# Two mixture stages: weight parts made outside the routing, shared products placed among its steps

**Trace summary.** One profiled execution on the slowest core, in us unless ns is written; L12 is line 12 of the kernel. 1 busy time (PEld: TensorE's weight loads), 2 busy tenths in 40 slices (PEclk: granted clock), 3 DMA queues, 4 the chain that ended last, 5 costly groups with the idle time before them and its releaser, 6 DMA issues. The chain is left out here.

```text
span 1443.0 us, 19896 instructions
## 1 busy us (share of the span) xinstructions
PE 1035.2 (72%) x5294; PEld 621.2 (43%) x5294; DVE 1014.5 (70%) x1945; ACT 731.0 (51%) x1456; POOL 483.8 (34%) x515
## 2 busy tenths in 40 slices
PE   1728787873447994147999999999999826678830
PEld 0302222222236884035555555555554514567730
DVE  5489999997683553866878787777777275926646
ACT  2746554525712442332667667666767566234322
POOL 4046666673432443614010101101010033324444
PEclk9959999996756998556999999999999958779975
DMA  2000000008201335200000000000000071014434
GB/s 73 0 0 0 1 0 0 0 0 189 99 0 49 123 123 169 77 1 22 15 15 22 15 22 22 15 22 15 22 15 15 1 200 59 1 40 131 129 94 127
DMA packets 57410, 69.39 MB, mean 48 GB/s; under 512 B 9676, under 2 KB 46146, under 8 KB 57346
## 3 DMA queue, kind: packets, MB, share of 16 engines
q1 hardware_dynamic: 49762, 47.89, 11.6%
q0 software_dynamic: 7584, 20.72, 4.9%
HBM read 39.48 MB, written 20.71 MB: 42 GB/s over the span
## 5 line engine op out<-in xcount | busy, mean ns | idle before, releaser
L1749 DVE TENSOR_REDUCE mx<-PS 128x1 f32<-128x512 f32 x512 | 326.3, 684 | 101.1 <-PE PS L1627 98.4
L1726 ACT ACTIVATE probs<-PS 128x512 f32<-128x512 f32 x512 | 277.8, 602 | 131.3 <-PE PS L1636 127.9
L1636 PE MATMUL PS<-qT_max,kT 128*128 128x512 f32 x512 | 223.4, 442 | 2.9 <-ACT qT_max L1716 0.7
L1627 PE MATMUL PS<-kT,qT 128*128 128x512 f32 x512 | 197.2, 411 | 1.3 <-ACT qT L1711 0.9
L695 POOL TENSOR_TENSOR hC<-h,Cb 128x1024 f32<-128x1024 f32 x64 | 150.6, 2353 | 80.9 <-DVE h L675 79.3
L1636 PEld LDWEIGHTS PS<-qT_max,kT 128*128 128x128 f32 x512 | 95.6, 188 | 134.2 <-ACT probs L1726 113.2
L1647 PE MATMUL PS<-probs,v_rows 128*32 128x512 f32 x1024 | 136.4, 604 | 13.8 <-DVE o L1772 13.1
L569 PE MATMUL PS<-hC,ident 128*128 128x512 f32 x256 | 129.7, 630 | 22.3 <-POOL hC L695 21.8
L675 DVE TENSOR_TENSOR_SCAN h<-dA,PS 128x1024 f32<-128x1024 f32 x64 | 145.5, 2275 | 0.0
L185 PE MATMUL PS<-ident,YN 128*128 128x128 f32 x128 | 34.6, 448 | 131.8 <-ACT YN L251 131.8
L1380 POOL MEMSET q_rows<- 128x32 f32 x30 | 3.9, 128 | 329.4 <-PE PS L1594 329.4
(11 more groups left out here) (374 smaller groups left out, 2206.6 us busy)
## 6 DMA issues: line engine op xcount, KB each, us to landing
kT<-k_turned SPq DMA_DIRECT2D x128, 64.0 KB, 2.0
ys_silu<-ty_silu SPq DMA_DIRECT2D x47, 128.0 KB, 1.7
ys_gelu<-ty_gelu SPq DMA_DIRECT2D x47, 128.0 KB, 1.7
w_lo_raw<-in_L_ffn_w SPq DMA_DIRECT2D x2, 1408.0 KB
w_lo_raw<-in_L_ffn_w SPq DMA_DIRECT2D x1, 2816.0 KB
X<-in_L_attn_x SPq DMA_DIRECT2D x4, 512.0 KB, 5.2
x_silu<-X SPq DMA_DIRECT2D x1, 2048.0 KB, 14.8
xs_silu<-YN SPq DMA_DIRECT2D x1, 2048.0 KB, 12.2
```

The lines of the kernel that those rows point to most:

```text
L1627: pe.matmul(PS[:, (NX * p + c) % MB, :], QT[:, p, i * P:(i + 1) * P], KT[:, p, h, :], start=True, stop=True).then_inc(s_ps.handle, 1)
L1636: pe.matmul(PS[:, SB0 + (NX * p + n) % SB, :], KT[:, p, h, k * P:(k + 1) * P], QM[:, p, :], start=True, stop=True)\
L1726: act.activation(PT[:, (TB * p + k) % PB_, h, :], PS[:, SB0 + (NX * p + n) % SB, :], ACT.Exp, scale=float(HD) ** -0.5).then_inc(p_ready.ha ...
L1749: dve.tensor_reduce(mx[:, p, c:c + 1], PS[:, (NX * p + c) % MB, :], AX.X, ALU.max).then_inc(max_done.handle, 1)
```

**Starting point.**

| what | value |
|---|---|
| profiled execution, its own time | 1444.86 us |
| span of its trace | 1443.0 us |
| TensorE / VectorE / ScalarE / GpSimd busy | 1035.2 / 1014.5 / 731.0 / 483.8 us |
| boundary into "silu", first statistics to last low part | 327.8 to 364.6 us |
| "silu", gate split to first expert tile | 365.6 to 454.7 us |
| of it VectorE from the copy of the scores to the first MAX8 | 378.7 to 407.1 us |
| of it counts ready | 413.8 us |
| attention's main steps begin | 664.8 us |
| output projection (turn, split, `wo`) | 1137.8 to 1156.9 us |
| "gelu", gate split to first expert tile | 1194.2 to 1287.3 us |
| of it counts ready | 1241.7 us |
| high part of 128x2048 (ScalarE) / its low part (GpSimd) | 1.9 / 4.7 us |
| low part of 128x512 on VectorE | 0.65 us |

**Reference program.**

```python
x = x + _layernorm(_L0_attn_ref(_layernorm(x), ...))   # state-space scan
x = x + _layernorm(_L0_ffn_ref(_layernorm(x), ...))    # mixture "silu"
x = x + _layernorm(_L1_attn_ref(_layernorm(x), ...))   # 32 heads of size 8, 8 key heads
x = x + _layernorm(_L1_ffn_ref(_layernorm(x), ...))    # mixture "gelu"

# "silu": 16 experts 256 -> 176 -> 256, 1 shared expert, 2 of 16 chosen
shared = silu(xf @ sw1[0]) @ sw2[0]
scores = sigmoid(xf @ gate_w.T)                # 4 groups of 4; the best 2 groups stay
tw, ti = top_k(masked, 2)                      # tw is divided by its sum
out = shared + sum_e combine[:, e:e+1] * (silu(xf @ w1[e]) @ w2[e])

# "gelu": 16 experts 256 -> 128 -> 256 with a gate, 2 shared, 2 of 16 chosen
y = gelu(x @ g[e] + gb[e]) * (x @ w1[e] + b1[e]); y = y @ w2[e] + b2[e]
out = x + sum(shared y) + sum_e combine[e] * y[e]
```

**Modification.** High parts of the weights move out of the routing: for "silu" into the boundary ahead of it (`more_act`), for "gelu" into the output projection (up weights) and the boundary (down weights). Low parts in the mixtures are made by VectorE; those of the "gelu" up weights by GpSimd in the output projection. The "silu" down weights are loaded at the start of the program, the "gelu" up weights at the start of attention's main steps, ahead of the key placements on the same queue. `select` shrinks to 48 columns that the products read as broadcasts. `shared_up`, `shared_down`, `full` and `low` stand in another order.

```diff
+    w_hi2, w_lo, w_early, w_loaded = sem("m_w_hi2"), sem("w_lo"), sem("w_early"), sem("w_loaded")
+    def high_part(chunks, n):
+        raw, hi, lo = chunks[n]
+        act.activation(hi, raw, ACT.Copy).then_inc(w_hi2.handle, 1)
+    def low_part(eng, chunks, n):
+        raw, hi, lo = chunks[n]
+        eng.wait_ge(w_hi2.handle, w_hi2.at(n + 1))
+        eng.wait_ge(w_lo.handle, w_lo.at(n))
+        pool.tensor_tensor(lo, raw, hi.bitcast(F32), ALU.subtract).then_inc(w_lo.handle, 1)
...
@@ boundary, scalar
+                if more_act is not None:
+                    more_act(eng, -1)
...
+                        if more_act is not None:      # behind each "y out"
+                            more_act(eng, q)
...
@@ sparse_moe, tensor
                     shared_up(0)
-                    shared_up(1)
                     (scores turned)
+                    shared_up(1)
                     shared_up(2)
                     shared_up(3)
                     shared_down(0)
-                    shared_down(1)
                     (counts -> ranks)
-                    shared_up(4)
-                    shared_up(5)
-                    shared_down(2)
+                    shared_down(1)
+                    for u in range(4, NU8):
+                        shared_up(u)
                     (hots -> index)
-                    shared_up(6)
-                    shared_up(7)
+                    shared_down(2)
                     shared_down(3)
...
-                            pe.matmul(to, OH[:, g * P:(g + 1) * P], b1p[:, :], start=True, stop=False)
+                            pe.matmul(to, OH[:, g:g + 1].to_broadcast([3 * SLOT, P]), b1p[:, :], start=True, stop=False)
...
@@ sparse_moe, gpsimd
-                    for n in range(shared_first, len(chunks)):
-                        low_part(n)
@@ sparse_moe, vector
+                    low_parts(first_lows)        # ahead of the routing
...
                     low(7)
+                    low_parts(last_lows)
...
@@ "silu": high parts by stage of the boundary
+            for n in {-1: (0, 1, 2), 0: (3, 4), 1: (5, 6, 7), 2: (8, 9, 10)}.get(stage, ()):
+                high_part(chunks, n)
...
+        sparse_moe(..., 3, (0, 5, 6, 1, 2, 3, 4), (7, 8, 9, 10), chunks, ys0, xs0, in_x=True)
...
@@ attention, main steps, sync: ahead of the key placements
+                        eng.dma_start(UR0[:, 0:NE, h], rows_of("r", 0, 0, NE)).then_inc(w_early.handle, 16)
+                        eng.dma_start(UR0[:, NE:E1, h], rows_of("s", 0, 0, SH)).then_inc(w_early.handle, 16)
+                        eng.dma_start(UR1[:, :, h], rows_of("r", 1, 0, R1)).then_inc(w_early.handle, 16)
...
@@ output projection
+                    eng.wait_ge(w_early.handle, w_early.at(16 * 10))
                     for t in range(NT):
...
+                        if t < N_UP:                   # N_UP = 7
+                            high_part(chunks2, t)
...
+                @block.gpsimd
+                def _(eng):
+                    for n in range(N_UP):
+                        low_part(eng, chunks2, n)
...
@@ "gelu": down weights, by stage of the boundary
+            for n in {-1: (N_UP,), 0: (N_UP + 1,), 1: (N_UP + 2,)}.get(stage, ()):
+                high_part(chunks2, n)
```

More of the change, by code:

```diff
@@ L309, in transpose_y @@
         return make, half_bank
+    HALF = H0 // 2
+    W2_AT = 192000
+    W2L = over("w2_lo", [HALF, 2 * (NE + 1), D], F32R, W2_AT)
+    W2_raw = over("w2_lo_raw", [HALF, 2 * (NE + 1), D], F32, W2_AT)
     scan_yT = YN[:, :, :].rearrange("p (k t) d -> p k (t d)", k=KD)
@@ L973, in _ @@
                         eng.wait_ge(x_saved.handle, x_saved.at(16))
[L974 to L981, removed]
-                    evacuate(0)
[L983 to L988, removed]
-                    evacuate(1)
[L990 to L993, removed]
+                    for u in (0, 1):
+                        acting(u)
+                    for u in (0, 1):
+                        high(u)
+                    for u in (2, 3):
+                        acting(u)
+                    evacuate(0)
+                    for u in (2, 3):
+                        high(u)
+                    evacuate(1)
+                    for u in (4, 5):
+                        acting(u)
+                    for u in (4, 5):
+                        high(u)
+                    for u in (6, 7):
+                        acting(u)
                     evacuate(2)
[L995 to L998, removed]
+                    for u in (6, 7):
+                        high(u)
                     evacuate(3)
[L1000 to L1008, removed]
                     def x_high(g):
@@ L1096, in _, with low_parts @@
                     dve.tensor_tensor(gl[:, :, :], gw_, gh[:, :, :].bitcast(F32), ALU.subtract).then_inc(gate_split.handle, 1)
[L1097 to L1100, removed]
+                    def low_parts(order):
+                        for n in order:
+                            raw, hi, lo = chunks[n]
+                            eng.wait_ge(w_hi2.handle, w_hi2.at(n + 1))
+                            dve.tensor_tensor(lo, raw, hi.bitcast(F32), ALU.subtract).then_inc(w_lo.handle, 1)
+                    low_parts(first_lows)
                     if gelu:
@@ L1144, in _ @@
                     chain(ins)
[L1145 to L1148, removed]
+                    low(0)
+                    low(1)
                     chain(dve.tensor_copy(indexf[:, :, :], index[:, :, 0:2]))
@@ L1160, in _ @@
                     dve.tensor_tensor(wsel[:, :, :], top[:, :, 0:2], norm[:, :].unsqueeze(2).to_broadcast([P, NT, 2]), ALU.mult)
+                    full(2)
+                    full(3)
+                    low(2)
+                    low(3)
                     eng.wait_ge(ranks_ready.handle, ranks_ready.at(1))
@@ L1186, in _ @@
                         chain(dve.tensor_reduce(eidf[:, gs], cmp, AX.X, ALU.add))
-                    dve.tensor_scalar(eid[:, :], eidf[:, :], float(NE - 1), None, ALU.min).then_inc(dve_chain.handle, 1)
-                    eng.wait_ge(dve_chain.handle, dve_chain.next())
-                    ins = dve.tensor_scalar(eidf[:, :], eidf[:, :], float(NE - 1), const("expert_row"), ALU.min, ALU.is_equal)
+                    ins = dve.tensor_scalar(eid[:, :], eidf[:, :], float(NE - 1), None, ALU.min)
+                    if gelu:
+                        ins = dve.tensor_scalar(OH[:, :], eidf[0:3 * SLOT, :], float(NE - 1), const("expert_row", 3 * SLOT), ALU.min, ALU.is_equal)
                     ins.then_inc(experts_ready.handle, 1)
[L1191 to L1194, removed]
                     eng.wait_ge(scores_turned.handle, scores_turned.at(1))
@@ L1201, in _ @@
                     dve.tensor_tensor(one_g, one_g, const("v1").unsqueeze(2).to_broadcast([P, 2 * NT, NG_]), ALU.mult).then_inc(hots_ready.handle, 1)
+                    low(4)
+                    low(5)
                     eng.wait_ge(index_ps.handle, index_ps.at(1))
@@ L1245, in sparse_moe @@
         counts += [(x, NU8) for x in (g_psum, acted, hi_done, lo_done)]
-        counts += [(x, NU8 if gelu else 0) for x in (u_psum, full_done)] + [(select_ready, 1 if gelu else 0), (bias_built, 1 if gelu else 0)]
+        counts += [(x, NU8 if gelu else 0) for x in (u_psum, full_done)] + [(bias_built, 1 if gelu else 0)]
         counts += [(x, NT) for x in (down_psum, down_out)] + [(x, NB) for x in (score_psum, sigmoids)]
@@ L1288, in program @@
     with ExitStack() as s:
[L1289 removed]
         _, region = sb_base(s, "region0", [P, 3584])
         W1H, W2H = sb(s, "w1_hi", [P, KD, NE + 1, H0], F32R), sb(s, "w2_hi", [HALF, 2 * (NE + 1), D], F32R)
[L1292 removed]
+        W1L, W1_raw = sb_low(s, "w1_lo", [P, KD, NE + 1, H0])
         gate = sb(s, "gate_silu", [NE, D])
         xs0, ys0, x_kept = (nc.dram_tensor(f"{n}_silu", sh, F32, kind="Internal").ap() for n, sh in (("xs", (T, D)), ("ys", (NTILE * P, D)), ("x", (T, D))))
[L1295 removed]
+        n_loads_of["silu"] = 2 * KD
         def loads(eng):
@@ L1309, in loads @@
             eng.dma_start(xs0.rearrange("(t p) d -> p t d", p=P), YN[:, :, :]).then_inc(x_stored.handle, 16)
-        make_y, y_src = transpose_y(scan_yT)
-        boundary("scan_to_silu", y_src, True, make_pe=make_y, split=(XH, XL), loads=loads, yq_at=region)
         def ups(k, e0, e1):
@@ L1318, in downs @@
             return tuple(w_[:, c0:c1, :].rearrange("p c d -> p (c d)") for w_ in (W2_raw, W2H, W2L))
-        chunks = [ups(0, NE, NE + 1), ups(1, NE, NE + 1), downs(2 * NE, 2 * NE + 2)]
-        chunks += [ups(k, e0, e0 + 8) for e0 in (0, 8) for k in range(KD)] + [downs(c0, c0 + 8) for c0 in range(0, 2 * NE, 8)]
-        sparse_moe(s, region, "silu", False, gate, (W1H, W1L), (W2H, W2L), H0, HALF, 2, 3, chunks, ys0, xs0, in_x=True)
+        chunks = [downs(2 * NE, 2 * NE + 2)] + [downs(c0, c0 + 8) for c0 in range(0, 2 * NE, 8)]
@@ new lines, in program, with weights_high @@
```

(79 more changed lines are left out.)

48 lines of the change are left out of this document (12 added, 36 removed).

**Effect.** New time over old: 0.9771, so faster.

The changed kernel takes 1413.0 us (median of 4 runs, 1411.9 to 1413.7) beside 1447.9 us before (4 runs, 1442.9 to 1449.2); the ratio is 0.9771, 95% interval 0.9755 to 0.9787.

| stretch | before | after | difference | forecast |
|---|---|---|---|---|
| start to the first transpose of the boundary into "silu" | 327.1 | 328.1 | +1.0 | 0 |
| boundary into "silu" | 38.2 | 40.1 | +1.9 | +7 |
| "silu", first copy of the gate to first expert tile | 89.4 | 62.2 | -27.2 | -22 |
| its expert tiles, up to attention's main steps | 210.1 | 211.1 | +1.0 | 0 |
| main steps, start to first key product | 5.7 | 19.5 | +13.9 | +14 |

What follows compares the result with a forecast made beforehand. VectorE's chain, held up by GpSimd, was taken to bound both routings. Gains of 44 us less 30 given back outside, plus 2 for the clock, took 1446.9 to 1431 us; 8 times in 10 between 1416 and 1447.

Steps and rivals of the forecast that it cites:

- a little: In "gelu", a small unsized gain from the new order, counted within that routing's 22 us.
- the 22 us of "gelu": Net gain in "gelu": 15 us of holds, 6.8 us of `select` wait, a little from order, less 3 us of low parts.
- the 7 us for the boundary: Boundary into "silu": 13 us of added ScalarE copies, partly in gaps of 2 us, would cost 7 us.
- That small steps wait for GpSimd: In both routings GpSimd's low parts hold VectorE's small steps; removal wins 24 us in "silu", 15 in "gelu".
- VectorE's low parts in its idle time: In "silu", about 9 us of down-weight low parts would fall where VectorE waited 10 us for the scores.
- The chain to the top-8: In "silu", copy of scores to MAX8 needs 28.4 us, unheld steps about 4; no GpSimd low parts wins 24.
- the 2 us that the forecast took off for low parts: In "silu", 24 us won became 22 net; 6 us of low parts fall mostly beside the last shared products.
- The selector: In "gelu", the 6.8 us for which TensorE waits for `select` would be won.
- The clock: A denser TensorE may find a better clock, 2 us more won.
- The output projection and the boundary into "gelu": Projection loses 7 us to 9 us on ScalarE and 21 of GpSimd low parts outlasting its 19; boundary loses 2.
- The keys behind the weights: Attention's start: up weights queue ahead of first keys, taking 21 us at 226 GB/s; first key product 14 us later.
- The way to slower that the forecast feared: Shared-output products bound the new order; each routing wins only 12 us, outside costs reach 35: 1458 us; slower overall 0.10.

**Why the prediction was right in direction and too small.**

The main cause of the 34.9 us is that GpSimd no longer makes weight parts while VectorE routes. With the low parts inside the two mixtures put back on GpSimd in the changed kernel, and nothing else, it took 1435.7 us instead of 1413.0: 22.7 us. In that kernel's trace, as in the one before, steps of 128x16 to 128x128 took up to 4.7 us beside GpSimd and 0.2 to 0.3 us without it. Moved alone on the kernel before, with all of them at the end of VectorE's chain, the low parts brought 16.4 us (1430.3 us), and the chain of "silu" from the copy of the scores to the first MAX8 fell from 28.4 to 4.1 us. The first of these runs tests "silu" above all (81.9 us instead of 62.2); for "gelu" the second is the evidence, where the counts came 14.3 us earlier.

The second cause is the new order of the shared products, which the forecast priced as "a little" inside the 22 us of "gelu" and at nothing in "silu". With the old order put back, the changed kernel took 1427.6 us: 14.6 us. Most of it lies in "gelu" (71.9 us instead of 64.0), the rest of what the stages show in "silu" (64.9 instead of 62.2).

This is the step that failed. The forecast took VectorE's chain as the bound and subtracted its holds, as if the shared experts' work between the steps of that chain cost nothing. In "gelu" the gather's index came 10.5 us earlier with the new order: 4.4 us because fewer shared steps stand ahead of the scores, 4.7 because VectorE's shared low parts no longer stand ahead of the counts, and 1.0 between the counts and their ranks. TensorE then bounds the stage, busy 57.3 of 64.0 us. A row of the kernel before had hinted at it (length, then busy us of TensorE, its weight loads, VectorE, ScalarE and GpSimd, granted clock, DMA share, GB/s):

```profile
1194.20:1287.30 93.10, 63.06 (x362) 51.47 (x362) 54.62 (x117) 38.90 (x51) 31.97 (x11) 0.81 0.05 16
```

TensorE was busy 63.1 of the 93.1 us, more than VectorE, so a forecast of 71 us for this stage left TensorE only 8 us of waits.

Against its own stages the forecast missed 5.2 us in "silu", 7.1 in "gelu", 5.1 in the boundary into "silu" and 1.7 in the output projection. The order accounts for 10.6 of these by stage sums. The second mis-sized term is the 7 us for the boundary, of which 1.9 were measured.

The two causes don't add up from either end. On the kernel before, the new order alone gave 1442.2 us beside 1444.8, a ratio of 0.9991 (0.9966 to 1.0017): while GpSimd works, the hold only moves to other steps. So the order is worth something here only after the holds are gone. The two mixtures can be followed over four kernels, from the first copy of the gate ("gelu": its split) to the first expert tile:

| kernel | "silu" us | "gelu" us | time us |
|---|---|---|---|
| before | 89.4 | 93.1 | 1446.7 |
| before, low parts on VectorE | 78.9 | 86.4 | 1430.3 |
| changed, old order | 64.9 | 71.9 | 1427.6 |
| changed | 62.2 | 64.0 | 1413.0 |

From the second line to the third 28.5 us go out of the mixtures, as the remaining low parts, the high parts and the selector leave their ends. In the profiled executions some 22 us of it are paid back outside, 14.1 before the first key product and 7.7 in the output projection and the boundary behind it; the medians differ by 2.7 us. No run separates the early high parts from the rest of this step.

Point by point:

- That small steps wait for GpSimd, and that nothing else makes them long, was right. The Trainium skill, "SBUF — State Buffer", section "Who interferes with whom", says that VectorE and GpSimd share one pair of ports to this memory, that one instruction takes it whole, and that a VectorE instruction is concerned if it has two inputs in that memory or runs in a two-port mode. The traces agree. The comparisons (two such inputs) and a `TENSOR_SCALAR` of 128x64 (3.88 us before, 0.20 after) are held. The copy of the scores out of PSUM took 0.42 us beside GpSimd's low parts when these were put back, and 0.43 us without them; MAX8 took 1.3 us for 16 in either case. Not every concerned step is held: one of 128x64 between two holds took 0.21 us.
- VectorE's low parts in its idle time: right. In "silu" they took 10.0 us and ended 0.6 us before the scores came. The 6.2 us at the end lay beside the last shared products and ended 0.6 us behind them.
- "silu": 27.2 us won instead of 22. The chain to the top-8 gave 24.2, as forecast. With the old order put back 24.5 of the 27.2 us remained, so the 2 us that the forecast took off for low parts were not paid; the order gave the other 2.7.
- "gelu": 29.1 us instead of 22. With the old order put back it was 21.2, so the miss is the order's 7.9.
- The selector: TensorE's wait of 6.8 us went, as forecast; with the wide selector back the kernel took 5.1 us more. In the changed kernel's profiled execution the last shared outputs came 2.4 us apart instead of 1.3, at a granted clock of 0.62 instead of 1.00 around them, which hides part of it there.
- The clock: the forecast gave 2 us for it. The same 362 products of "gelu" kept TensorE busy 57.3 us at 0.91 instead of 63.1 at 0.81, and since TensorE bounds that stage now, part of its 29.1 us is the clock's. In "silu" the busy time rose from 45.6 to 48.1 us, and outside the mixtures no stretch got shorter by more than 0.4 us. What the clock gave in sum no run separates.
- The boundary into "silu": forecast +7 us, measured +1.9. ScalarE's busy time there rose from 22.8 to 35.6 us, and its idle time fell from 15.4 to 4.5: most of the copies went into waits of ScalarE, where the forecast had counted half of them as in the way. VectorE was busy 29 us before and after.
- The output projection and the boundary into "gelu": forecast +9, measured +7.3. The forecast had GpSimd's low parts outlast the projection, and they did, by 0.7 us: the projection's own last copy ended 25.6 us after its start instead of 19.1, since ScalarE's copies of the weights stood between its other steps. The boundary itself did not grow.
- The keys behind the weights: forecast +14, measured +13.9. The first key product stood idle for 14.8 us instead of 0.9. The size is partly luck: the weights moved at 288 GB/s and not at the 226 of the forecast, 16 us instead of 21 as an estimate, but the slow first 2 us and the keys' own transfer (2.9 us) came on top. With the first step's keys put ahead of the weights the product came 14.3 us earlier, but the second step's keys then waited behind the weights for 7.2 us, and the whole kernel took 1405.2 us, 7.8 less, of which the main steps show 4.8.
- The way to slower that the forecast feared, shared products that hold up the index so that each mixture wins only 12 us (1458 us), did not come: the mixtures won 27.2 and 29.1 us, and TensorE waited for VectorE's hots ahead of the index product (4.1 and 1.5 us), not the other way round.

What stays open: the stage sums of the profiled executions (31.4 us) are 3.4 us below the difference of the medians, and the order's 14.6 us by medians are 12.5 by profiles; single executions of one kernel differ by 2 to 8 us, and by 14 us over the ten runs of the kernel before with the new order, so these remainders can't be assigned to a stage.

**What to carry to other kernels.**

When one engine's holds are taken out of a chain, look at once for the next bound in that stage: its busy time is in the same row. Look also at what other work stands between the chain's steps. Here its order was worth 14.6 us once the holds, worth 22.7, were gone, and nothing measurable before. Work put ahead of a latency-bound transfer in the same queue delays it: here by 13.9 us. Moving only the first transfer forward passed about half of that wait (7.2 us) on to the second.

**What was not expected of the hardware.**

- In this kernel a product reads one column of its stationary operand as 128 equal ones at no cost: 98 ns for the weight load either way.
- GpSimd hardly lost time to the hold. Its low part of 128x2048 took 4.6 us in the output projection, where no step of VectorE was held, and 4.5 to 4.9 in the routings where steps were.
- Which steps are held moves with the start of GpSimd's work. In the kernel before with the new order alone the scores' chain of "silu" was free, two pairs of shared low parts took 7.2 and 9.2 us instead of 1.3, and the time stayed the same.
